# Two attention layers with ternary and expert networks on 8 cores: the ternary weights are rounded by VectorE's conversion to int8

## The diff under test

ScalarE's pass over each piece goes. VectorE's first pass now reads the loaded float32 piece, multiplies by the scale, clips at 1 and writes int8 into the bytes of `w12` where the result will lie; that conversion rounds. Its second pass reads the int8, clips at -1 and writes fp8 in place. The first pass waits for the load itself and for the scale. The slot is given back after the first pass. The steps and their order stay.

```diff
+    w1_int, w2_int = w1.bitcast(mybir.dt.int8), w2.bitcast(mybir.dt.int8)
...
     def raw_used(eng, name):
...
         elif name[0] == "t":
-            after(eng, tern_made, int(name[1]))
+            after(eng, tern_rounded, int(name[1]))
...
-                elif st[0] == "tern":
-
-                    j = st[1]
-                    landed(act, f"t{j}")
-                    act.wait_ge(mean_made, 2)
-                    nc.scalar.activation(slot(f"t{j}"), slot(f"t{j}"), ACT.Identity, bias=round_up[:, 0:1],
-                                         scale=wscale[:, j // 4:j // 4 + 1]).then_inc(tern_scaled.sem, 1)
...
             def ternary(j):
 
-                part = slot(f"t{j}")
-                after(dve, tern_scaled, j)
-                nc.vector.tensor_scalar(part, part, -ROUND, 1.0, ALU.add, ALU.min).then_inc(tern_clipped.sem, 1)
-                after(dve, tern_clipped, j)
                 m, q = divmod(j, 4)
-                dst = w1[:, :, 512 * q:512 * q + 512] if m == 0 else w2[:, 4 * q:4 * q + 4, :]
-                nc.vector.tensor_scalar(dst, chunked(part), -1.0, None, ALU.max, saturate=False).then_inc(tern_made.sem, 1)
+                whole, dst = ((w[:, :, 512 * q:512 * q + 512] if m == 0 else w[:, 4 * q:4 * q + 4, :])
+                              for w in ((w1_int, w1), (w2_int, w2))[m])
+                landed(dve, f"t{j}")
+                dve.wait_ge(mean_made, 2)
+                nc.vector.tensor_scalar(whole, chunked(slot(f"t{j}")), wscale[:, m:m + 1], 1.0, ALU.mult, ALU.min)\
+                    .then_inc(tern_rounded.sem, 1)
+                after(dve, tern_rounded, j)
+                nc.vector.tensor_scalar(dst, whole, -1.0, None, ALU.max, saturate=False).then_inc(tern_made.sem, 1)
```

More of the change, by code:

```diff
@@ L250, in program @@
                                  sb("wscale", [P, 2], F32))
-    round_up, inv_f = sb("round_up", [P, 1], F32), sb("inv_f", [P, 1], F32)
+    inv_f = sb("inv_f", [P, 1], F32)
     rms, zmax, zclip, zrec, zmul, zback = (sb(n, [P, NT], F32) for n in ("rms", "zmax", "zclip", "zrec", "zmul", "zback"))
@@ L371, in program @@
     abs_made, tot_made, tot_psum, mean_made = count("abs_made", range(8)), sem("tot_made"), sem("tot_psum"), sem("mean_made")
-    tern_scaled, tern_clipped, tern_made = (count(n, range(8)) for n in ("tern_scaled", "tern_clipped", "tern_made"))
+    tern_rounded, tern_made = count("tern_rounded", range(8)), count("tern_made", range(8))
     rms_step, rms_made, b2_added = sem("rms_step"), sem("rms_made"), sem("b2_added")
@@ L391, in program @@
     interT_done, ihi_made, ilo_made = sem("interT_done"), sem("ihi_made"), sem("ilo_made")
-    N_CONSTS = 8
+    N_CONSTS = 7
     def after(eng, counter, event):
@@ L1518, in constants @@
                 nc.gpsimd.memset(inv_f[:, :], 1.0 / F).then_inc(consts, 1)
-                nc.gpsimd.memset(round_up[:, :], ROUND).then_inc(consts, 1)
                 nc.gpsimd.memset(neg_scale[:, :], -SCALE).then_inc(number_made, 1)
@@ L1522, in constants @@
                     nc.gpsimd.memset(number[:, e:e + 1], float(e)).then_inc(number_made, 1)
-                pool.wait_ge(consts, 6)
+                pool.wait_ge(consts, 5)
                 nc.gpsimd.affine_select(out=ident[:, :], in_=ident[:, :], compare_op=ALU.not_equal, fill=1.0, base=0,
                                         pattern=[[-1, P]], channel_multiplier=1).then_inc(consts, 1)
+                pool.wait_ge(consts, 6)
+                nc.gpsimd.tensor_copy(ident_bf[:, :], ident[:, :]).then_inc(consts, 1)
                 pool.wait_ge(consts, 7)
-                nc.gpsimd.tensor_copy(ident_bf[:, :], ident[:, :]).then_inc(consts, 1)
-                pool.wait_ge(consts, 8)
                 nc.gpsimd.memset(bo_sel[:, :], 0.0).then_inc(ones_made, 1)
```

## What the kernel has to compute

```python
def weight_quant(w):
    scale = 1.0 / jnp.clip(jnp.mean(jnp.abs(w)), 1e-05)
    q = jnp.clip(jnp.round(w * scale), -1.0, 1.0) / scale
    return w + jax.lax.stop_gradient(q - w)

def bitlinear(x, w, b):
    xq = act_quant(rmsnorm(x))
    wq = weight_quant(w)
    return jnp.einsum('bsd,fd->bsf', xq, wq) + b

x = x + xattn(layernorm(x), ctx, ctx, ...)     # layer 0, 16 heads of 32
h = gelu(bitlinear(layernorm(x), w1, b1))      # w1: 2048 x 512
x = x + bitlinear(h, w2, b2)                   # w2: 512 x 2048
x = x + xattn(layernorm(x), ctx, ctx, ...)     # layer 1
x = x + experts(layernorm(x), ...)             # 8 experts, top 2
```

## The kernel as it stood

| what | before |
|---|---|
| time, median of 3 runs | 425.85 us (425.55 to 427.36) |
| the profiled execution's own time | 426.22 us |
| its span on the slowest core (core 4) | 424.6 us |
| busy share: TensorE, VectorE, ScalarE, GpSimd | 94%, 79%, 61%, 13% |
| granted TensorE clock, by core | 0.992 to 1.000 |

### Profiler output for the unedited kernel

The page is one execution under the profiler, slowest core; times in us unless marked ns, Lnnn a source line. Parts: engine busy times, 40 slices in busy tenths (PEclk is TensorE's granted clock), DMA queues, the critical chain, the costliest instruction groups (busy, mean ns, idle before and its releaser), DMA issues.

```text
span 424.6 us, 7244 instructions; the slowest of 8 cores (418.4 to 424.6 us)
## 1 busy us (share of the span) xinstructions
PE 398.6 (94%) x2833; PEld 193.5 (46%) x2833; DVE 335.7 (79%) x408; ACT 261.0 (61%) x309; POOL 56.4 (13%) x105
## 2 busy tenths in 40 slices
PE   3999799998899989999989999889999999999996
PEld 1445344443455534444444534324565544445443
DVE  3386178899768889999999769997156989999963
ACT  4465263366998952247686457367999966585730
POOL 9451000000000001414304600003000000000000
PEclk9999989999999999999999999989999999999999
DMA  8987869987539551362741554010025499999900
GB/s 233 297 263 211 171 196 223 240 258 227 199 107 296 168 172 71 90 115 69 168 137 55 187 143 136 2 25 2 2 81 163 159 264 322 322 310 331 303 7 25
DMA packets 44611, 71.66 MB, mean 169 GB/s; under 512 B 4169, under 2 KB 16458, under 8 KB 44450
## 3 DMA queue, kind: packets, MB, share of 16 engines
q1 hardware_dynamic: 44002, 70.15, 57.4%
q10 hardware_dynamic: 576, 1.05, 0.9%
HBM read 57.44 MB, written 1.05 MB: 138 GB/s over the span
## 4 chain that ended last, share of the span: by engine, by line
PE 74%; ACT 8%; DVE 7%; DMA 6%; issue 3%; SPq 1%; POOL 1%; DVEq 0%; ACTq 0%
PE banks L562 9%; PE banks L563 9%; PE banks L564 9%; PE banks L678 5%; ACT probs L1041 5%; PE banks L703 4%; PE banks L731 4%; PE banks L855 3%; PE banks L857 3%; PE banks L856 3%; DVE maxima L1174 3%; PE banks L736 3%; PE banks L799 3%; PE banks L817 3%; DMA q_stack<-stage 2%
## 5 line engine op out<-in xcount | busy, mean ns | idle before, releaser
L1174 DVE TENSOR_REDUCE maxima<-banks 128x2 f32<-128x1024 f32 x64 | 74.5, 1217 | 5.5 <-PE banks L678 5.5
L1041 ACT ACTIVATE probs<-banks 128x1024 f32<-128x1024 f32 x64 | 61.8, 1025 | 4.3 <-PE banks L703 3.8
L993 ACT ACTIVATE stage<-banks,qkv_bias 128x512 f16<-128x512 f32 x32 | 22.0, 687 | 62.7 <-PE banks L564 56.5
L678 PE MATMUL banks<-k_stack,q_stack 97*128 97x512 f16 x128 | 34.3, 389 | 6.8 <-DVE maxima L1174 3.7
L1415 DVE SCALAR_TENSOR_TENSOR stage<-banks,qkv_bias,stage 128x512 f16<-128x512 f32 x32 | 23.8, 746 | 20.8 <-ACT stage L993 20.8
L703 PEld LDWEIGHTS banks<-q_stack,k_stack 99*128 99x128 f16 x384 | 25.2, 98 | 27.6 <-ACT probs L1041 19.4
L703 PE MATMUL banks<-q_stack,k_stack 99*128 99x128 f16 (+1 forms) x384 | 35.3, 238 | 2.5 <-ACT probs L1041 1.9
L563 PE MATMUL banks<-ctx_hl,w_hi 128*128 128x512 f16 x96 | 37.1, 387 | 0.0
L564 PE MATMUL banks<-ctx_hl,w_lo 128*128 128x512 f16 x96 | 37.0, 386 | 0.0
L562 PE MATMUL banks<-ctx_hl,w_hi 128*128 128x512 f16 x96 | 37.0, 385 | 0.0
L731 PE MATMUL banks<-probs,v 128*32 128x128 f32 (+1 forms) x768 | 34.4, 312 | 2.4 <-ACT probs L1041 2.4
(11 more groups left out here) (225 smaller groups left out, 821.7 us busy)
## 6 DMA issues: line engine op xcount, KB each, us to landing
k_stack<-stage SPq DMA_DIRECT2D x72, 128.0 KB, 3.4
raw<-in_gu SPq DMA_DIRECT2D x8, 1024.0 KB, 5.4
v<-in_gu SPq DMA_DIRECT2D x8, 1024.0 KB, 9.3
raw<-in_w1T SPq DMA_DIRECT2D x6, 1024.0 KB, 5.7
raw<-in_w2T SPq DMA_DIRECT2D x6, 1024.0 KB, 7.1
raw<-in_w SPq DMA_DIRECT2D x5, 1024.0 KB, 5.4
raw<-in_dw SPq DMA_DIRECT2D x4, 1024.0 KB, 9.7
v<-in_dw SPq DMA_DIRECT2D x4, 1024.0 KB, 8.3
```

What stands on the lines that cost most here:

```text
L678: mm = nc.tensor.matmul(pairs[MAX_PAIR[st]][:, i, :], q_stack[0:ROWS_MAX, h, P * t:P * t + P], k_stack[0:ROWS_MAX, h, S * c:S * c + S], st ...
L993: nc.scalar.activation(stage[:, j % STAGES, 0, :], bank[pair_bank(st)], ACT.Identity, bias=bias)\
L1041: nc.scalar.activation(probs[:, i_st % 2, 2 * j:2 * j + 2, :], pairs[j][:, :, :], ACT.Exp, scale=SCALE).then_inc(exp_done.sem, 1)
L1174: nc.vector.tensor_reduce(maxima[:, g, 2 * j:2 * j + 2, t:t + 1].rearrange("p h o -> p (h o)"), pairs[MAX_PAIR[st]][:, :, :], AX, ALU.max) ...
```

## On the chip

New time over old: 0.9911, so faster.

| what | before | after |
|---|---|---|
| ratio after/before | | 0.9911, 95% interval 0.9889 to 0.9933 |
| median of 23 runs each | 427.36 us | 424.02 us |
| profiled execution's own time | 426.22 us | 421.92 us |
| its span on the slowest core | 424.6 us (core 4) | 420.3 us (core 2) |
| mean span of the eight cores | 421.4 us | 418.2 us |

The ratio leaves out slow executions (a die disturbed at a lower clock, or over 1.5% above the fastest of the same kernel); the medians do not. Applied to 425.85 us it gives 422.1 us, 3.8 us less (2.9 to 4.7).

The account below looks back on a forecast made before the run. The prediction took TensorE, at 2.86 us a step, to set the pace of layer 0's score stage once ScalarE was relieved: 425.85 - 3.4 + 0.2 = 422.65, rounded to 422.7 us, with a range of 421.0 to 425.2 us.

Parts of the forecast that it names:

- ScalarE's queue: Layer 0's score stage: exponentials of 1.93 us plus passes adding 1.05 make 2.98 us a step, holding up TensorE's 2.86.
- 3.4 us of waiting: Layer 0's score stage: TensorE's 15 steps take 46.32 us, 42.9 at 2.86 each; the rest is waiting.
- the last exponentials were late: End of score stage: they start at 152.11, after piece 7's 5.26 us load, which waits for VectorE's second pass, and ScalarE's pass.
- VectorE's int8 passes: VectorE's two passes a piece in the score stage: each put at the 1.22 us of before.
- The feared half speed: Strongest way to the other side: int8 passes of 2.3 us, about 17 us on VectorE, kernel about 428 us.
- VectorE's last ternary piece: End of score stage: it would end at about 152, just when TensorE's sums are ready, with little new waiting.
- 0.2 us is lost behind the stage: Behind the score stage TensorE is nearly full, so most of the 3.4 us reaches the end, 0.2 lost.
- the waiting term: The 3.4 us of TensorE's waiting in layer 0's score stage that the forecast subtracts.

## Looking back

### Why the prediction was right, and where its terms were off

The main cause of the measured gain of 3.8 us (ratio 0.9911, 0.9889 to 0.9933): eight ScalarE passes of 2.10 us no longer stand in its in-order queue ahead of the exponentials that TensorE needs in the score stage of layer 0. "The stage" is the time from the first to the last group of 24 value matmuls there, 15 steps. With a pass of the same length put back in the changed kernel, at the same eight places, that no other engine waits for, the mean stage of the eight cores went from 42.34 to 45.87 us (46.40 in the kernel before) and the ratio to 0.9995 (0.9947 to 1.0043).

- That ScalarE's queue, with 2.98 us of work a step against TensorE's 2.86, holds TensorE up: right, but not evenly, as that average suggests. On the core profiled before, 1.6 us were lost in the first step, 1.9 in the last and 1.1 in three of the 13 between; the other ten ran at TensorE's own 2.85 or 2.86. In the changed kernel every step but the last takes TensorE's own 2.85 us and ScalarE is idle 0.91 us in each. With passes of half the elements put back (1.24 us each) the middle lost nothing, and the first and last steps lost 0.9 us together.
- That the change removes 3.4 us of waiting: right in kind, too small. The sum took 15 steps of 2.86 us, but the last step has no scores left and takes 1.75, so on a core that opens at the full clock the stage takes 41.70 us and 4.6 of its 46.32 us were waiting. As a mean of the eight cores it fell by 4.1 us, since four cores began it at the lower clock; in the kernel before two cores did, at no cost that shows.
- That the last exponentials were late because the load of the last weight piece waited for VectorE's second pass: the load of 5.26 us was on the chain, but ScalarE's idle time for it was 0.30 us. With the slots given back late again in the changed kernel, the stage took a mean of 42.15 us against 42.34; the earlier slot brings nothing that can be seen there. What the late load cost the kernel before is not shown apart; it may be the 0.4 us of the last step that ScalarE's pass alone did not bring back (3.26 us against 3.67).
- That VectorE's int8 passes cost what the old ones did, 1.22 us each: they take 1.28 and 1.23, 0.5 us more over all eight pieces and off the path. The feared half speed of 2.3 us a pass did not come.
- That VectorE's last ternary piece ends about when TensorE's sums are ready: it ended at 152.69 us, the sums at 152.60. It is a near thing. With the old rounding kept and done by VectorE as a third pass a piece, the last divisions started 50.0 to 51.4 us behind the first value group, against 43.7 to 45.4 in the changed kernel, TensorE stood still for them, on six cores came back at the lower clock for a while, and the kernel took 1.016 (1.0086 to 1.0235) of the time before.
- That 0.2 us is lost behind the stage: from its last value group to TensorE's end the cores took a mean of 266.8 us before and 266.3 after, so nothing was.

The forecast of 422.7 us and the 422.1 us that the ratio gives are close in part by luck: the waiting term was 1.2 us too small, and the four openings at the lower clock took part of that away again. The stage's gain of 4.1 us lies within the measured interval of 2.9 to 4.7; whether the 0.3 us between it and the 3.8 is anything but spread stays open.

### What to carry to other kernels

Work that no other engine waits for still costs when it stands in an in-order queue between two steps of a tight exchange. Count it against the idle time that the queue has in a step (here 0.91 us a step, 1.82 over the two steps to a pass): in the middle of the stage passes of 1.24 us cost nothing and passes of 2.10 us cost 1.1 us in all. Look at the ends of the stage by themselves, where a pass can stand right ahead of work that is awaited: there the short passes cost 0.9 us and the long ones 3.1. Before moving work to another engine, count that one's room too, in the same stage: here VectorE had room for the two passes with nothing to spare at the end (its last pass ended 0.1 us after TensorE's sums), and a third made the kernel slower than it had been. Count the steps of a stage with their own lengths, since first and last are often not like the others.

### What the runs showed that was not expected

- A low granted clock can be hidden behind another wait and come out once that is taken away: first steps that opened at the lower clock (0.50 to 0.57) took 4.15 and 4.32 us in the kernel before, where the other cores' took 4.4 to 4.7, and 3.8 to 4.5 us in the changed one, where the others' took 2.85.
- A late engine cost twice: with three passes on VectorE, 6.50 us of TensorE's waiting on one core were followed by some 4 us at a granted clock of 0.52, with matmuls of 0.63 us in place of 0.38. On four of the eight cores it also came late with a small row of maxima, and TensorE waited 1.5 to 2.8 us for it in the middle of the stage, in which its matmuls had been freed of ScalarE.
- ScalarE's pass took 2.09 us over float16 in place and 2.10 over float32; half the elements took 1.24 us, more than half the time.
